# A fused attention stack on 8 cores: the masked rows of a quad's shifted queries written by two engines instead of one

## The diff under test

The four copies of a quad are shared out: ScalarE writes the rows of heads 0 and 1, VectorE those of heads 2 and 3. VectorE's two stand in the step of the transpose, behind that step's maximum and shift and ahead of its copy-out. A second semaphore counts VectorE's half; TensorE waits for both before it reuses the bank and before it reads the masks, and GpSimd waits for both before it clears the pads of the queries.

```diff
 # TensorE, bank_free
                     pe.wait_ge(sem[name], count)
+                    if name == "attention_turned_shift":
+                        pe.wait_ge(sem["attention_turned_shift_rest"], count)
 # TensorE, shifted_scores
                 pe.wait_ge(sem["attention_turned_shift"], ph.at("turned_shift", v // ph.per_quad + 1))
+                pe.wait_ge(sem["attention_turned_shift_rest"], ph.at("turned_shift", v // ph.per_quad + 1))
 # ScalarE, shifted_turned
-                for i in range(4):
+                for i in range(2):
                     rows = slice(32 * i, 32 * i + 32)
                     last = copy(q_mask[rows, 4 * g + i, of_block(block)], SC[n % 3][rows, 0:P])
                 last.then_inc(sem["attention_turned_shift"], 1)
 # VectorE
+            def shifted_turned(ph, quad):
+                n = ph.scores_of(("turn", quad))
+                dve.wait_ge(sem["attention_scores"], n + 1)
+                g, block = quad % QUADS, quad // QUADS
+                for i in range(2, 4):
+                    rows = slice(32 * i, 32 * i + 32)
+                    last = nc.vector.tensor_copy(q_mask[rows, 4 * g + i, of_block(block)], SC[n % 3][rows, 0:P])
+                last.then_inc(sem["attention_turned_shift_rest"], 1)
 # VectorE, attention
                             maximum(ph, step)
                         if step < ph.units and (step + 1) % ph.per_quad == 0:
                             shift_queries(ph, step // ph.per_quad)
+                        for quad in range(ph.quads):
+                            if step == ph.turn_step(quad):
+                                shifted_turned(ph, quad)
                         v = step - ph.lead - 2
                         if v > 0 and v % ph.per_quad == 0:
                             quad_copy(ph, v // ph.per_quad - 1)
 # GpSimd, clear_block_pads
                 pool.wait_ge(sem["attention_turned_shift"], ph.at("turned_shift", (s + 1) * QUADS))
+                pool.wait_ge(sem["attention_turned_shift_rest"], ph.at("turned_shift", (s + 1) * QUADS))
```

## The program it belongs to

```python
def _mha(q_in, kv_in, wq, bq, wk, bk, wv, bv, wo, bo):   # x: 256 rows of 128 per core, HD = 8
    q = (q_in @ wq.T + bq).reshape(b, -1, HEADS, HD).transpose(0, 2, 1, 3)
    k = (kv_in @ wk.T + bk).reshape(b, -1, HEADS, HD).transpose(0, 2, 1, 3)
    v = (kv_in @ wv.T + bv).reshape(b, -1, HEADS, HD).transpose(0, 2, 1, 3)
    p = jax.nn.softmax(jnp.einsum('bhqd,bhkd->bhqk', q, k) * HD ** (-0.5), axis=-1)
    o = jnp.einsum('bhqk,bhkd->bhqd', p, v)
    return o.transpose(0, 2, 1, 3).reshape(b, -1, WIDTH) @ wo.T + bo
h = _layernorm(x, ln1_g, ln1_b);  x = x + _mha(h, h, ...)        # phase self2
h = _layernorm(x, ln2_g, ln2_b);  x = x + _mha(h, context, ...)  # phase cross2
h = _layernorm(x, ln3_g, ln3_b);  x = x + gelu(h @ mlp_w1.T + mlp_b1) @ mlp_w2.T + mlp_b2
```

## The kernel as it stood

| | us |
|---|---|
| measured, median of 3 (lowest to highest) | 338.83 (337.4 to 339.06) |
| profiled execution, its own time | 338.21 |
| its span in the profile, slowest core (core 0) | 336.4 |
| busy over the span: TensorE / VectorE / ScalarE | 283.9 / 184.5 / 178.4 |
| busy in 208 to 220 us (start of self2): TensorE / VectorE / ScalarE | 10.50 / 10.12 / 6.95 |
| busy in 220 to 232 us (rest of self2): the same | 9.30 / 5.71 / 10.29 |
| busy in 240 to 255 us (start of cross2): the same | 11.83 / 12.88 / 7.52 |
| busy in 255 to 270 us (middle of cross2): the same | 12.97 / 10.33 / 10.78 |

### One profiled run, no edit

The page is one execution under the profiler, slowest core; times in us unless marked ns, Lnnn a source line. Parts: engine busy times, 40 slices in busy tenths (PEclk is TensorE's granted clock), DMA queues, the critical chain, the costliest instruction groups (busy, mean ns, idle before and its releaser), DMA issues.

```text
span 336.4 us, 5716 instructions; the slowest of 8 cores (333.1 to 336.4 us)
## 1 busy us (share of the span) xinstructions
PE 283.9 (84%) x2088; PEld 204.3 (61%) x2088; DVE 184.5 (55%) x464; ACT 178.4 (53%) x434; POOL 28.7 (9%) x48
## 2 busy tenths in 40 slices
PE   0587879989899999999997996878789889869595
PEld 0466757867587777768774765645454445655343
DVE  0364884751677666762347667964697662444212
ACT  0345555751366656661723444694257668368452
POOL 5010190000200000000100100000000000100300
PEclk9999998997999999999999999799969999979969
DMA  6994000000000000000000000000000000000000
GB/s 143 258 346 154 1 1 2 0 2 0 0 2 1 2 0 3 0 3 0 2 0 0 2 0 1 0 2 3 1 0 2 3 0 2 2 0 1 2 2 16
DMA packets 2477, 8.06 MB, mean 24 GB/s; under 512 B 721, under 2 KB 1458, under 8 KB 2066
## 3 DMA queue, kind: packets, MB, share of 16 engines
q1 hardware_dynamic: 2450, 7.70, 7.9%
HBM read 7.57 MB, written 0.13 MB: 23 GB/s over the span
## 4 chain that ended last, share of the span: by engine, by line
PE 65%; DVE 17%; ACT 7%; issue 4%; DMA 3%; POOL 2%; SPq 0%; DVEq 0%; POOLq 0%; ACTq 0%
PE heads_out L1026 7%; PE turned L524 6%; PE heads_out L939 6%; PE scores L541 4%; DVE nmax L1898 4%; PE scores L904 4%; PE turned L925 3%; DMA values<-fold_dram 3%; PE scores L482 3%; PE chain_bank L609 3%; PE scores L483 3%; PE scores L484 3%; PE chain_bank L524 3%; PE queries_m L482 2%; PE heads_out L524 2%
## 5 line engine op out<-in xcount | busy, mean ns | idle before, releaser
L1898 DVE TENSOR_REDUCE nmax<-scores 128x1 f32<-128x512 f32 (+1 forms) x96 | 65.0, 685 | 13.7 <-PE scores L904 9.4
L541 PE MATMUL scores<-wv_hi 128*128 128x512 f32 x146 | 39.5, 411 | 0.6 <-ACT xz L1177 0.4
L1368 ACT ACTIVATE probs<-scores,nmax 128x256 f32<-128x256 f32 (+1 forms) x64 | 36.6, 577 | 5.9 <-DVE nmax L1898 5.9
L939 PE MATMUL heads_out<-probs_t,keys 128*9 128x128 f32 x640 | 26.8, 281 | 6.6 <-ACT probs_t L1388 3.5
L541 PEld LDWEIGHTS scores<-wv_hi 128*128 128x128 f32 x146 | 26.8, 194 | 6.1 <-ACT xz L1177 0.7
L524 PE MATMUL turned<-first,probs 128*128 128x128 f32 x192 | 29.1, 274 | 0.7 <-ACT probs L1368 0.5
L1026 PE MATMUL heads_out<-probs_t,values 128*64 128x256 f32 x192 | 25.9, 407 | 2.3 <-issue 2.3
L1388 ACT ACTIVATE probs_t<-turned 128x512 f32<-128x512 f32 x48 | 26.3, 595 | 2.1 <-PE turned L925 1.1
L524 PEld LDWEIGHTS turned<-first,probs 128*128 128x128 f32 x192 | 23.1, 141 | 5.8 <-ACT probs L1368 1.7
L939 PEld LDWEIGHTS heads_out<-probs_t,keys 128*9 128x9 f32 x640 | 13.5, 91 | 21.1 <-issue 10.6
L1099 ACT ACTIVATE query_masks<-scores 32x128 fp32r<-32x128 f32 x64 | 17.1, 267 | 16.1 <-PE scores L524 15.5
(11 more groups left out here) (297 smaller groups left out, 577.1 us busy)
## 6 DMA issues: line engine op xcount, KB each, us to landing
kept<-kept_dram SPq DMA_DIRECT2D x1, 1536.0 KB, 24.1
values<-fold_dram SPq DMA_DIRECT2D x1, 1024.0 KB, 10.6
kept<-kept_dram SPq DMA_DIRECT2D x1, 1024.0 KB, 20.4
rows<-rows_dram SPq DMA_DIRECT2D x1, 960.0 KB, 15.0
keys<-fold_dram SPq DMA_DIRECT2D x1, 896.0 KB, 18.4
keys<-late_dram SPq DMA_DIRECT2D x1, 528.0 KB, 14.2
values<-wv_dram SPq DMA_DIRECT2D x1, 512.0 KB, 12.3
late<-late_dram SPq DMA_DIRECT2D x1, 384.0 KB, 21.5
```

The lines of the kernel that those rows point to most:

```text
L541: nc.tensor.matmul(SC[2][:, :], split["wv1"][0][:, 0:128], split["wv1"][0][:, 512:1024], start=True, stop=True)
L939: last = nc.tensor.matmul(O[32 * i:32 * i + E2 + 1, 0:P], v_heads[ph.name[:2] if ph.direct else ph.name][:, kb, 4 * g + i, :], ring[:, slo ...
L1368: last = nc.scalar.activation(out, src, ACT.Exp, bias=nmax[:, h * QB + qb:h * QB + qb + 1], accum_out=sums[:, qb, h:h + 1])
L1898: nc.vector.tensor_reduce(nmax[:, at:at + width], src, AX.X, ALU.max, negate=True).then_inc(sem["attention_max"], 1)
```

## On the chip

Run time went up by 2.1%.

The changed kernel takes 345.25 us (344.67 to 345.72), against 338.47 us for the kernel before: a ratio of 1.021, 95% interval 1.0174 to 1.0246. It is slower by 6.8 us, where no measurable change was forecast.

What follows compares the result with a forecast made beforehand. VectorE was taken to pace self2 and ScalarE to close cross2's middle rounds: about +2.4 us and about -2.6 us sum to -0.2 us, giving 338.6 us, no measurable change, with 336.4 to 340.8 us expected.

Steps and rivals of the forecast that it cites:

- ScalarE closes the loop in cross2: Cross2's middle: transpose, ScalarE's four copies and four exps, output products set the round; two copies fewer shorten about five by 0.5 us.
- the gain at the last quad: Cross2's last quad: 0.5 us more gained, beside the shortened middle rounds.
- 0.5 us per quad: Self2, paced by VectorE: its two added PSUM copies, 289 ns each, estimated at 0.5 us for the two.
- Six of eight quads, less 0.55 us at the last one: Self2: 0.5 us lost for about six quads, +3.0 us; 0.55 returned at the last by halved ScalarE work; about +2.4.
- The copies stand right ahead of the copy-out: Self2's later rounds: TensorE's output products wait 0.67 us for VectorE's copy-out, and the new copies precede it in the same step.
- in cross2's middle VectorE's copies cost nothing: Cross2's middle: VectorE idles 0.42 us where its copies would stand, its copy-out is in another step; they cost almost nothing.
- its start loses: Cross2's start: 0.4 us lost, since VectorE is busy with maxima there.

## Looking back

### Why the prediction was wrong

**The main cause.** The kernel is slower because VectorE sets the pace of the first of the two attentions (self2) and got two more copies into every round of it, a round being the time from VectorE's shift of one quad (4 heads by 128 queries) to that of the next. With the copies shared in the second attention (cross2) only, self2 on core 0 went from 26.90 us back to 21.78, what it took before the change, and the kernel to 339.67 us, a ratio of 1.0021 (0.9983 to 1.006) instead of 1.021. The loss scales with what VectorE copies: with one row of four on VectorE instead of two the rounds at self2's start took 2.05 us, between 1.61 before and 2.36 with two. The forecast was 2.4 us lost in self2 and 2.6 gained in cross2; core 0 lost 5.12 and 1.41.

**"ScalarE closes the loop in cross2": this step failed, and with it the 2.5 us that it was to give.** They were expected from five rounds shortened by 0.5 us. The rounds in the middle of cross2 take 4.64 us before and after. With ScalarE making two of a quad's four copies and nobody the other two, so that VectorE paid nothing, they took 4.63 to 4.65 us still, and the exps waited 0.40 us for TensorE's shifted scores. The error was to read the releaser of the output products' 0.67 us wait, the last exp, as the only one. VectorE's copy-out ended 0.11 us before that exp, and in the kernel before, the changed one and the one with two copies left out the products started 0.14 to 0.15 us after its end: two chains tied, and only one was shortened. The other, as these distances are read, runs over TensorE's scores, the last maximum, the shift and the copy-out, and has no ScalarE in it; no run shortened it. Of the rest of cross2's sum, the gain at the last quad came (0.39 us of the 0.5).

**"0.5 us per quad" in self2: too small.** It is 0.75 us (2.36 - 1.61 in the first rounds, 3.29 - 2.54 in the middle ones). Two copies take 0.60 us, not 0.5; the rest is overlap that VectorE loses. Before, the maximum started 0.08 us after the shift instruction's start; now copies and maximum start only after their predecessor's end, and the distance is 0.83 us (212.31 to 213.14). One copy from partition 96 added 0.44 us to a round (2.05 - 1.61), a copy of the same size from partition 0 only 0.18 (1.79 - 1.61). The Trainium skill, "VectorE: DVE Perf Modes", section "Two Vector instructions with no wait between them", says that a Vector instruction whose input or output starts in another group of 32 partitions than in the last one that used the same memory is held until all earlier ones have finished. The two copies agree with it.

**"Six of eight quads, less 0.55 us at the last one": the count held, the last quad had the wrong sign.** In self2 the 0.5 us were counted for six quads, and 0.55 were to come back behind the last. The rounds of self2 lost 3.74 us on core 0: 0.75 us in four of six, 0.57 and 0.17 in two that had been longer before. The first of these two had run at a mean granted TensorE clock of 0.78 (1.79 us; 1.60 to 1.61 at 1.00, full speed, on three other cores); the second, 2.19 us, fell to 1.91 with ScalarE's copies halved, so ScalarE had filled it in part. The tail behind the last shift lost 1.38 us: the copies stand ahead of the copy-out there too, and in its last step VectorE waits 1.07 us for the transpose before it may copy out. Halving ScalarE's copies alone gave the tail 0.08 us (7.90 to 7.82).

**"The copies stand right ahead of the copy-out": right.** With only their order swapped the middle rounds fell from 3.29 to 2.55 us, the tail from 9.28 to 7.83, and the kernel took 340.53 us. Right too that in cross2's middle VectorE's copies cost nothing, and that its start loses, but 0.72 us on core 0 instead of 0.4 with the copies shared in cross2 only, and 1.79 in the changed kernel, where the clock was lower in the third round (4.72 us at 0.82 instead of 3.63 at 1.00).

**Not in the sum: TensorE's clock.** On three of the eight cores self2 took 30.1 us or more instead of 26.9. There TensorE ran the tail at a lower granted clock (0.58 on the mean on one core, where another kept 1.00 in the same stretch). These cores ran the third round of cross2 at 1.00 and took 1.1 us less there than the five others, and ended in the same range (342.5 to 342.9 us in a range of 340.5 to 343.1). From these rounds I estimate that every core lost 1.1 us or more to the clock in one phase or the other; why it fell where it did, and how much of the 6.8 us is the clock's, stays open.

### What to carry to other kernels

Before work is moved from one engine to another, ask of each phase which engine the next round waits for, and look at every wait of that instruction, not only at the one that the profile names as releaser: here a second chain that ended 0.11 us earlier took the whole gain of the rounds. Count what an added instruction holds, from the start of the instruction ahead to that of the one behind, rather than its duration. And if an engine must take on work in a phase that it paces, put it behind what others wait for: in the rounds where a copy-out was due, the same 0.60 us of copies cost 0.75 us ahead of it and nothing behind it.

### What the runs showed of the hardware that was not expected

- A VectorE copy of 32 partitions by 128 columns from PSUM took 0.44 us of a round when it began at partition 96 and 0.18 us when it began at partition 0; its own duration differed little (296 ns against 272).
- The same rounds of waiting left TensorE at full clock on five cores and at its lower level for some time on three, with 3.2 us of difference in one phase.
